# A product of ones, 512 columns wide, ahead of the outer products of a recurrence

### What does this kernel compute?

```python
def step(s, t):
    x_t, b_t, c_t = t
    s = jnp.clip(s * A + b_t[:, None, :] * x_t[:, :, None], -10.0, 10.0)
    y = jnp.sum(c_t[:, None, :] * s, axis=-1)
    return (s, y)
_, ys = jax.lax.scan(step, s0, xs)
```

### Which lines change?

Every call of `outer` (one for four steps, 128 in all) writes, before its first outer product and behind the wait for that product's bank, one product of two bf16 tiles of ones, 128 rows deep, 128 by 512, over the whole bank. The tile of ones is already in the kernel; `spread` repeats its 128 columns four times. The outer products that follow write over the bank (`start=True`).

```diff
                         for pair in (2 * q, 2 * q + 1):
                             if h == 0 and pair >= 4:
                                 pe.wait_ge(steps, 8 * (pair - 3))
+                            if h == 0 and pair % 2 == 0:
+                                pe.matmul(u_bank[pair % 4][:], T.all_ones[:], spread(T.all_ones[:], [[0, 4], [1, P]]), start=True, stop=True)
                             r, a = pair % 4, pair // 4 % 2
```

### What does the profiler show before the change?

One profiled execution on the slowest core, in us unless ns is written; L12 is line 12 of the kernel. 1 busy time (PEld: TensorE's weight loads), 2 busy tenths in 40 slices (PEclk: granted clock), 3 DMA queues, 4 the chain that ended last, 5 costly groups with the idle time before them and its releaser, 6 DMA issues. The chain is left out here.

```text
span 887.1 us, 15868 instructions
## 1 busy us (share of the span) xinstructions
PE 699.6 (79%) x5129; PEld 515.3 (58%) x5129; DVE 638.2 (72%) x2766; ACT 278.1 (31%) x941; POOL 381.7 (43%) x445
## 2 busy tenths in 40 slices
PE   5548996268999998998978999999999724699800
PEld 4427996145666656555656656666665522699800
DVE  7664773348898888898868898879889666377422
ACT  3203654214321124423324423212322321265400
POOL 0066421875354464454554444414431006543075
PEclk9998998556585557656757655557555655699955
DMA  9502221100000000000100000000000000222133
GB/s 279 146 15 64 70 60 38 39 0 2 1 1 1 17 10 1 1 1 2 48 1 1 1 2 1 25 1 2 1 1 1 25 24 16 51 71 65 34 87 103
DMA packets 41137, 29.03 MB, mean 33 GB/s; under 512 B 5408, under 2 KB 37760, under 8 KB 41056
## 3 DMA queue, kind: packets, MB, share of 16 engines
q1 hardware_dynamic: 36032, 18.67, 7.5%
q0 software_dynamic: 4544, 9.32, 4.6%
q10 hardware_dynamic: 480, 0.04, 0.0%
HBM read 16.61 MB, written 11.40 MB: 32 GB/s over the span
## 5 line engine op out<-in xcount | busy, mean ns | idle before, releaser
L1326 DVE CUSTOM_DVE_ANT_0 sc_state<-sc_scaled,bank 128x128 f32<-128x128 f32 x1024 | 246.0, 280 | 78.3 <-PE bank L976 76.8
L976 PE MATMUL bank<-sc_xd,sc_wb 32*128 32x256 f32 x1024 | 250.8, 602 | 21.4 <-DVE sc_state L1326 20.9
L1318 DVE TENSOR_TENSOR sc_scaled<-sc_state,bank 128x128 f32<-128x128 f32 x1024 | 243.2, 277 | 0.0
L976 PEld LDWEIGHTS bank<-sc_xd,sc_wb 32*128 32x128 f32 x1024 | 144.8, 285 | 86.8 <-DVE sc_state L1326 51.2
L991 PE MATMUL bank<-sc_state,sc_cm 128*32 128x128 f32 x2048 | 125.0, 387 | 0.8 <-issue 0.8
L610 ACT ACTIVATE e_hidden<-bank,e_weights 128x128 f32<-128x128 f32 x312 | 88.9, 369 | 91.2 <-PE bank L576 75.7
L991 PEld LDWEIGHTS bank<-sc_state,sc_cm 128*32 128x32 f32 x2048 | 69.5, 147 | 76.7 <-issue 35.1
L660 POOL DMA_INDIRECT e_rows<-tokens,take_from x78 | 77.5, 994 | 65.0 <-PE bank L568 45.3
L585 PE MATMUL bank<-e_weights,e_hidden 128*128 128x128 f32 x624 | 87.8, 286 | 12.4 <-ACT e_hidden L610 11.7
L625 DVE COPY e_weights<-tables 128x1156 f32 x78 | 67.6, 867 | 33.9 <-issue 33.9
L585 PEld LDWEIGHTS bank<-e_weights,e_hidden 128*128 128x128 f32 x624 | 80.4, 202 | 14.0 <-ACT e_hidden L610 13.0
(11 more groups left out here) (229 smaller groups left out, 847.8 us busy)
## 6 DMA issues: line engine op xcount, KB each, us to landing
ffn_out<-e_outs SPq DMA_DIRECT2D x78, 64.0 KB, 1.5
tokens<-xn SPq DMA_DIRECT2D x8, 512.0 KB, 4.8
x<-L_attn_x SPq DMA_DIRECT2D x4, 512.0 KB, 6.3
tables<-L_ffn_W SPq DMA_DIRECT2D x1, 2048.0 KB, 9.3
tables<-L_ffn_W SPq DMA_DIRECT2D x8, 256.0 KB, 7.2
out<-x SPq DMA_DIRECT2D x8, 256.0 KB
e_rows<-tokens,take_from POOLq DMA_INDIRECT x78
tables<-L_ffn_b SPq DMA_DIRECT2D x1, 512.0 KB, 6.3
```

The source lines that it names most:

```text
L976: last = pe.matmul(u_bank[pair % 4][:, h * 256:(h + 1) * 256], wb[rows, m, h, a, :], xd[rows, m, :, :].rearrange("p i d -> p (i d)"), star ...
L1318: dve.tensor_tensor(scaled[:, h, :], state[:, old, h, :], decay[:, h, :], ALU.mult).then_inc(steps, 1)
L1326: dve._custom_dve(ADD_CLIP, out=state[:, new, h, :], in0=scaled[:, h, :], in1=u_bank[pair % 4][:, at:at + D], s0=10.0, s1=-10.0).then_inc( ...
```

### What were the times without the change?

| | |
|---|---|
| time, median of 3 runs | 868.14 us (864.04 to 873.03) |
| profiled execution: span | 887.1 us |
| mean granted clock of TensorE, as a share of 2.4 GHz | 0.681 |
| TensorE matmuls, busy | 699.6 us (79%) |
| VectorE, busy | 638.2 us (72%) |
| recurrence, first to last outer product | 186.8 to 692.1 us |

### What was predicted before the run?

VectorE and TensorE were taken to alternate as the recurrence's bound, TensorE's pace depending on its clock. 55 of 76.8 us come back, about 30 us of filler stays exposed, about 25 us net: 845 us, range 798 to 910.

### What happened to the run time?

The edit cost 2.1% of the run time.

With the change the kernel took 884.57 us (median of 4 runs, 882.12 to 889.37), against 870.24 us before (864.04 to 873.03, with one more run taken beside it). The ratio is 1.021, with a 95% interval from 1.014 to 1.028: slower, though whether by 2% or more is not settled. The profiled executions, at 887.1 us before and 887.6 after, hide this. The profiled run before was a long one outside the recurrence: in the one after, the recurrence began 8.3 us earlier (first outer product at 178.5 us instead of 186.8), and the part behind the last outer product was 9.9 us shorter (185.1 us instead of 195.0). From the first outer product to the last it is 505.3 us before (186.8 to 692.1) and 524.0 us after (178.5 to 702.5), 18.7 us more.

What follows compares the result with a forecast made beforehand.

Steps and rivals of the forecast that it cites:

- What the product costs: Added products on TensorE: 0.52 us each at 1.2 GHz, 0.29 at 2.4; up to 67 us at an unchanged clock.
- That idle time would hide about a third: TensorE in the recurrence: slack hides about a third of the filler's 67 us, so some 40 us would show.
- That one product makes the clock rise more often and brings 55 of VectorE's 76.8 us of waiting back: Recurrence: denser full-array work brings more clock rises, but also falls again; 55 of 76.8 us of waiting come back.
- That work on the full array is what raises the clock: TensorE in the recurrence: the rise at about 434 us follows 2.08 us of full-array products; the added product fills all rows.
- The 76.8 us as the most that could come back: VectorE's clipped add waits 76.8 us on TensorE's outer products; the most to regain if TensorE were always early enough.
- The way to the other side: Clock stays, TensorE remains the bound in low stretches and pays the filler: about 908 us; slower by over 1%, chance 0.40.

### Why was the prediction wrong?

The forecast was 845 us, faster, with a range from 798 to 910. The measured 884.57 us (870.24 before) lies inside the range and on the other side.

**The main cause.** One added product, 512 columns wide, takes TensorE 0.54 us at 1.2 GHz for every four steps, and does not bring the clock to 2.4 GHz for long enough to pay for it. The granted clock over the recurrence was 0.62 where it had been 0.59, and VectorE's wait for the outer products grew from 76.8 to 97.7 us. The width of the added product is most of what costs: with the product narrowed to 64 columns at the same place, the kernel took 872.36 us, and the wait was 76.8 us again. Why one product raises the clock so little stays open; that larger doses raise it is shown below.

**What the product costs: close, in part by luck.** The estimate was 0.52 us at 1.2 GHz and 0.29 at 2.4 GHz, from the outer products' rows; 0.54 us was measured, and 0.31 at 2.4 GHz (246.64 to 246.95 us with the change). All 128 were put at 67 us and their records show 69.9. But the estimate took over the pace of fp32 products on 32 rows for a bf16 product on 128, and nothing in the rows showed that the two agree. That idle time would hide about a third, leaving some 40 us at an unchanged clock, had no row behind it: a third off 67 us leaves 45, and either figure (22 or 27 us hidden) takes most of TensorE's whole idle time over the recurrence, 29.1 us. The 40 us came out of the right order: with a product of the same duration on only 32 output partitions the kernel took 899.52 us, 32 us over the 867.55 of before, at a granted clock of 0.60 in the recurrence.

**That one product makes the clock rise more often and brings 55 of VectorE's 76.8 us of waiting back: this is the step that failed.** None of it came back; the wait grew by 20.9 us. In the profile the clock rose 8 times in the recurrence instead of 10, and stood at 2.4 GHz for 123 us instead of 92. In one stretch with the change, from 400 to 476 us, TensorE's records leave no gap at all and the clock stays at 0.50. The trace of before already spoke against the step: from 520 to 604 us TensorE's records leave no gap either, and the clock is at 0.50 throughout. Inside that stretch lies this window (length; busy us and instructions of PE, PEld, DVE, ACT and POOL; granted clock, DMA share, GB/s):

```profile
550.00:600.00 50.00, 50.00 (x328) 33.54 (x328) 39.71 (x198) 10.59 (x28) 13.77 (x19) 0.50 0.04 12
```

The gain needed more of the same work: with two such products in place of one the clock was at 0.78 and the kernel took 863.82 us, about as before, and with four it was at 0.96 and the kernel took 822.45 us, with VectorE busy for 440.26 of 457 us. So that added work raises the clock was right, and how much of it one product brings was not: here a small dose paid the price at 1.2 GHz, and a large one paid a smaller price at 2.4 GHz. The Trainium skill, page "TensorE: Matmul & The Clock Gate", section "What's actually happening", says that "the default state is throttled, and activity releases the throttle". The runs with two and four products agree with it (0.78 and 0.96); the stretch of 76 us warns that a gapless row of matmul records, whose ends are modelled, does not show that the throttle will be released.

**Why the small dose hurts more than its size suggests.** VectorE goes through four steps in 3.25 us where it does not wait (in the run with four products, from the start of one decay product at 300.49 us to the one four steps later at 303.74):

```profile
300.49 0.48 DVE L1321 TENSOR_TENSOR sc_scaled<-sc_state,bank 128x128 f32<-128x128 f32 x2
...
303.74 0.48 DVE L1321 TENSOR_TENSOR sc_scaled<-sc_state,bank 128x128 f32<-128x128 f32 x2
```

Over the whole recurrence VectorE is busy for 3.46 us in four steps, its other work included (442.48 us over 128 groups). Before, a group of four steps without a side product took TensorE 3.02 us at 1.2 GHz, less than VectorE's 3.25, so it could make up for the side products. With the added product it takes 3.56 us, more than VectorE. At 1.2 GHz TensorE would then fall behind even without side products, and only a stretch at 2.4 GHz lets it catch up. That fits the fall of its idle time (29.1 to 14.3 us over the recurrence); it is read from the rows and was not tried by itself.

**That work on the full array is what raises the clock: not needed in the array's columns, open for its rows.** The forecast argued from the 2.08 us of full-array products ahead of a rise at 434 us, and from the added product filling all rows where the outer products use 32. Most rises of that trace do come in or just behind such a group (at 212, 246, 342, 369, 403, 434, 475, 502 and 605 us, nine of ten), but other groups of the kind bring none: at 535.20 and 566.17 us two passed while the clock stood at 0.50 from 513 to 605 us. Four products that write only 32 output partitions gave a clock of 0.95 and 823.51 us (one run), as four full ones did (0.96 and 822.45 us). They still fill all 128 rows; an added product on 32 rows was not tried, so what the rows do stays open. With one product the full array was better by 15 us (884.57 against 899.52), which is not explained.

**The 76.8 us as the most that could come back: too high.** The longest single wait in it is 20.8 us, ahead of the first step, when the first outer product is not made yet; it stands in every run (21.0 us with the change, 22.3 with four products). That leaves 56 us for the clock to win, of which four products won 45 (867.55 to 822.45). The window from 440 to 444 us before, at 2.4 GHz, was read as VectorE setting the pace; VectorE is busy for only 2.98 of its 4 us and waits 1.02 us for an outer product in it (ending at 442.76 us).

The waits of VectorE, in all, times, and the longest, before and with four products:

```profile
DVE sc_state L1326 <- PE bank L976: 76.8, 47, 20.8
```

```profile
DVE sc_state L1329 <- PE bank L979: 35.2, 8, 22.3
```

**The way to the other side.** It was named as a clock that stays as it is, with TensorE paying for the product at 1.2 GHz, at 908 us. The mechanism is the one that came; the size was too large, as idle time and, it seems, a somewhat higher clock took more of the 69.9 us.

### What carries over to other kernels?

Added work that was to keep TensorE's clock up paid here only in the largest dose tried: one product in four steps cost 14 us, two were about even, and four gained 45 us, so a first dose that loses says little about the idea, and two or three doses should be measured together with the granted clock over the stage. Look first in the trace of before for a long stretch without a gap that is still at the low clock; here there was one of 84 us, a sign that a little more work may not raise it. Before adding it, compare the two engines' times for one turn at the low clock: here 0.54 us took TensorE from 3.02 to 3.56 us, across VectorE's 3.25. And take one-off waits at a stage's start out of the sum before calling a wait the gain to be had.

### What was not expected of the hardware?

- The granted clock stayed at 1.2 GHz through 76 us in which TensorE's matmul records leave no gap (76.00 of 76.00 us, clock 0.50, with the change); the kernel before had done the same from 520 to 604 us.
- More added products made the whole recurrence shorter: 526 us with one, 499 with two, 457 with four, at a granted clock of 0.62, 0.78 and 0.96.
- Four products that fill a quarter of the array (128 rows by 32 columns) held the clock as well as four that fill it: 0.95 (one run) against 0.96.
